# Deeper load rings and whole attention rows in the last stage, and row gathers two routed phases ahead

## The diff under test

In the last stage `ys_b`, `y1_b`, `y2_b` and `at_b` have three buffers, the product and the output are built in place in two `s_b` buffers, and the gate is taken in place in `ys_b`. SP requests `at_b`, `y1_b` and `y2_b` of step h+3 ahead of its wait for step h's output, `ys_b` of h+3 and `xr_b` of h+2 behind it; the first attention rows, the bias and one `xr_b` are requested once the shared stage is done. `satt_scr` is laid out so that a row of `at_b` is one piece of 4 KB where it was four of 1 KB. ACT rearranges the rows of steps 0 and 1 inside the last routed block, PE begins step 0 without waiting for that block's copies, and DVE sums the experts one step ahead. In the routed stage POOL requests `xg` of block b+1 in the pass that stores block b-3 and loads block b's weights, ahead of those loads; before it requested `xg` of block b there, behind the first of the eight loads.

```diff
-    satt_dram = scratch("satt_scr", [H, NST, 128, ST])
+    satt_dram = scratch("satt_scr", [H, 128, NST * ST])
...
+    at_b = [sbuf(f"at_b{i}", [128, HID], BF16, c4) for i in range(3)]
+    bo_sb = sbuf("bo_sb", [128, HID], F32, c4)
+    xr_b = [sbuf("xr_b0", [128, HID], F32, c4)]
     c4.close()
-    bo_sb = sbuf("bo_sb", [128, HID], F32)
-    y1_b = [sbuf(f"y1_b{i}", [128, HID], F32) for i in range(2)]
-    y2_b = [sbuf(f"y2_b{i}", [128, HID], F32) for i in range(2)]
-    ys_b = [sbuf(f"ys_b{i}", [128, HID], F32) for i in range(2)]
-    xr_b = [sbuf(f"xr_b{i}", [128, HID], F32) for i in range(2)]
-    at_b = [sbuf(f"at_b{i}", [128, HID], BF16) for i in range(2)]
+    y1_b, y2_b, ys_b = [], [], []
+    for i in range(2):
+        y1_b.append(sbuf(f"y1_b{i}", [128, HID], F32))
+        y2_b.append(sbuf(f"y2_b{i}", [128, HID], F32))
+        ys_b.append(sbuf(f"ys_b{i}", [128, HID], F32))
+    y1_b.append(sbuf("y1_b2", [128, HID], F32))
+    y2_b.append(sbuf("y2_b2", [128, HID], F32))
     at_c = [sbuf(f"at_c{i}", [128, HID], BF16) for i in range(2)]
-    sg_b = sbuf("sg_b", [128, HID], F32)
-    s_b = sbuf("s_b", [128, HID], F32)
-    o_b = [sbuf(f"o_b{i}", [128, HID], F32) for i in range(2)]
+    ys_b.append(sbuf("ys_b2", [128, HID], F32))
+    s_b = [sbuf(f"s_b{i}", [128, HID], F32) for i in range(2)]
+    xr_b.append(sbuf("xr_b1", [128, HID], F32))
...
-            dst = bass.AP(satt_dram.tensor, st * 128 * ST,
-                          [[ST, 128], [NST * 128 * ST, H], [1, ST]])
+            dst = bass.AP(satt_dram.tensor, st * ST,
+                          [[NST * ST, 128], [NST * 128 * ST, H], [1, ST]])
...
+        def at_load(h):
+            if h >= 3:
+                y.wait_ge(a_at, h - 2)
+            y.dma_start(out=at_b[h % 3][:], in_=satt_dram[h]).then_inc(d_at[h % 3], 16)
+
+        def xr_load(h):
+            if h >= 2:
+                y.wait_ge(v_o, 2 * (h - 1))
+            y.dma_start(out=xr_b[h % 2][:],
+                        in_=xs_d[h * 128:(h + 1) * 128, :]).then_inc(d_xr[h % 2], 16)
+
+        def y_load(h):
+            if h >= 3:
+                y.wait_ge(v_z, 2 * (h - 2))
+            rows = slice(h * 128, (h + 1) * 128)
+            rows2 = slice(TC + h * 128, TC + (h + 1) * 128)
+            y.dma_start(out=y1_b[h % 3][:], in_=y_dram[rows, :]).then_inc(d_y1[h % 3], 16)
+            y.dma_start(out=y2_b[h % 3][:], in_=y_dram[rows2, :]).then_inc(d_y2[h % 3], 16)
+
+        def ys_load(h):
+            if h >= 3:
+                y.wait_ge(v_o, 2 * (h - 2) - 1)
+            y.dma_start(out=ys_b[h % 3][:],
+                        in_=ysh_dram[h * 128:(h + 1) * 128, :]).then_inc(d_ys[h % 3], 16)
+
+        y.wait_ge(p_shd, NG * 4)
+        y.wait_ge(d_ysh[0], 16 * NG // 2)
+        y.wait_ge(d_ysh[1], 16 * NG // 2)
+        for h in range(3):
+            at_load(h)
+        y.dma_start(out=bo_sb[:], in_=bass.AP(bo_d.tensor, 0, [[0, 128], [1, HID]])
+                    ).then_inc(d_bo, 16)
+        xr_load(0)
+        y.wait_ge(p_used, NBLK * USE)
+        ys_load(0)
+        ys_load(1)
         y.wait_ge(d_y[0], 16 * HALF)
         y.wait_ge(d_y[1], 16 * HALF)
-        y.dma_start(out=bo_sb[:], in_=bass.AP(bo_d.tensor, 0, [[0, 128], [1, HID]])
-                    ).then_inc(d_bo, 16)
-        y.wait_ge(d_ysh[0], 16 * NG // 2)
-        y.wait_ge(d_ysh[1], 16 * NG // 2)
+        y_load(0)
+        y_load(1)
+        xr_load(1)
+        ys_load(2)
+        y_load(2)
         for h in range(H):
-            rows = slice(h * 128, (h + 1) * 128)
-            if h >= 2:
-                y.wait_ge(v_z, 2 * (h - 1))
-                y.wait_ge(v_o, 2 * (h - 1))
-                y.wait_ge(a_at, h - 1)
-            y.dma_start(out=ys_b[h % 2][:], in_=ysh_dram[rows, :]).then_inc(d_ys[h % 2], 16)
-            y.dma_start(out=y1_b[h % 2][:], in_=y_dram[rows, :]).then_inc(d_y1[h % 2], 16)
-            y.dma_start(out=y2_b[h % 2][:],
-                        in_=y_dram[TC + h * 128:TC + (h + 1) * 128, :]).then_inc(d_y2[h % 2], 16)
-            y.dma_start(out=xr_b[h % 2][:], in_=xs_d[rows, :]).then_inc(d_xr[h % 2], 16)
-            ap = bass.AP(satt_dram.tensor, h * NST * 128 * ST,
-                         [[ST, 128], [128 * ST, NST], [1, ST]])
-            y.dma_start(out=at_b[h % 2][:], in_=ap).then_inc(d_at[h % 2], 16)
-            if h >= 1:
-                y.wait_ge(v_o, 2 * h)
-                y.dma_start(out=out_d[(h - 1) * 128:h * 128, :],
-                            in_=o_b[(h - 1) % 2][:]).then_inc(d_out, 16)
-        y.wait_ge(v_o, 2 * H)
-        y.dma_start(out=out_d[(H - 1) * 128:H * 128, :],
-                    in_=o_b[(H - 1) % 2][:]).then_inc(d_out, 16)
-        y.wait_ge(d_out, 16 * H)
+            if h + 3 < H:
+                at_load(h + 3)
+                y_load(h + 3)
+            y.wait_ge(v_o, 2 * (h + 1))
+            y.dma_start(out=out_d[h * 128:(h + 1) * 128, :],
+                        in_=s_b[h % 2][:]).then_inc(d_out[h % 2], 16)
+            if h + 3 < H:
+                ys_load(h + 3)
+            if h + 2 < H:
+                xr_load(h + 2)
+        y.wait_ge(d_out[0], 16 * H // 2)
+        y.wait_ge(d_out[1], 16 * H // 2)
...
         for b in [1] + list(range(3, NBLK)):
             if b >= 3:
                 y_store(b - 3)
+            if 3 <= b < NBLK - 1:
+                gather(b + 1)
             if b == NBLK - 1:
-                gather(b)
                 for c in range(4):
                     g.wait_ge(p_used, (NBLK - 3) * USE + 2 * c + 2)
                     g.dma_start(out=slot[0][:, c * 8192:(c + 1) * 8192],
@@ -517,8 +551,8 @@
                 y_store(NBLK - 3)
             for c in range(8):
                 ex_load(b, c)
-                if c == 0 and 3 <= b < NBLK - 1:
-                    gather(b)
+            if b == 1:
+                gather(3)
         y_store(NBLK - 2)
         y_store(NBLK - 1)
...
-        t.wait_ge(v_y, NBLK * 2)
-        t.wait_ge(a_y, NBLK * 2)
+        t.wait_ge(v_xT, NBLK * 2)
         t.wait_ge(v_hT, NBLK * 2)
         for h in range(H):
             t.wait_ge(a_at, h + 1)
+            if h == 1:
+                t.wait_ge(v_y, NBLK * 2)
+                t.wait_ge(a_y, NBLK * 2)
...
+            if b == NBLK - 1:
+                s.wait_ge(p_xT, 2 * NBLK)
+                at_copy(0)
+                at_copy(1)
...
-        at_copy(0)
         for h in range(H):
-            if h + 1 < H:
-                at_copy(h + 1)
             s.wait_ge(v_z, 2 * (h + 1))
-            if h >= 1:
-                s.wait_ge(v_o, 2 * h - 1)
-            s.activation(out=sg_b[:], in_=ys_b[h % 2][:], func=AF.Silu).then_inc(a_silu, 1)
+            s.activation(out=ys_b[h % 3][:], in_=ys_b[h % 3][:], func=AF.Silu).then_inc(a_silu, 1)
+            if h + 2 < H:
+                at_copy(h + 2)
...
+        def z_sum(h):
+            i = h % 3
+            v.wait_ge(d_ys[i], 16 * (h // 3 + 1))
+            v.wait_ge(d_y1[i], 16 * (h // 3 + 1))
+            v.scalar_tensor_tensor(ys_b[i][:], y1_b[i][:], p1[:, h:h + 1], ys_b[i][:],
+                                   ALU.mult, ALU.add).then_inc(v_z, 1)
+            v.wait_ge(d_y2[i], 16 * (h // 3 + 1))
+            v.wait_ge(v_z, 2 * h + 1)
+            v.scalar_tensor_tensor(ys_b[i][:], y2_b[i][:], p2[:, h:h + 1], ys_b[i][:],
+                                   ALU.mult, ALU.add).then_inc(v_z, 1)
+
+        z_sum(0)
         v.wait_ge(d_bo, 16)
         for h in range(H):
             i = h % 2
-            v.wait_ge(d_ys[i], 16 * (h // 2 + 1))
-            v.wait_ge(d_y1[i], 16 * (h // 2 + 1))
-            v.scalar_tensor_tensor(ys_b[i][:], y1_b[i][:], p1[:, h:h + 1], ys_b[i][:],
-                                   ALU.mult, ALU.add).then_inc(v_z, 1)
-            v.wait_ge(d_y2[i], 16 * (h // 2 + 1))
-            v.wait_ge(v_z, 2 * h + 1)
-            v.scalar_tensor_tensor(ys_b[i][:], y2_b[i][:], p2[:, h:h + 1], ys_b[i][:],
-                                   ALU.mult, ALU.add).then_inc(v_z, 1)
+            if h + 1 < H:
+                z_sum(h + 1)
             v.wait_ge(p_wo, h + 1)
-            if h >= 1:
-                v.wait_ge(v_o, 2 * h - 1)
+            if h >= 2:
+                v.wait_ge(d_out[i], 16 * (h // 2))
             for n in range(4):
                 c = slice(n * 512, (n + 1) * 512)
-                v.tensor_add(s_b[:, c], pb[i * 4 + n][:, 0:512], bo_sb[:, c]).then_inc(v_s, 1)
+                v.tensor_add(s_b[i][:, c], pb[i * 4 + n][:, 0:512], bo_sb[:, c]).then_inc(v_s, 1)
             v.wait_ge(v_s, 4 * (h + 1))
             v.wait_ge(a_silu, h + 1)
-            if h >= 2:
-                v.wait_ge(d_out, 16 * (h - 1))
-            v.tensor_mul(o_b[i][:], s_b[:], sg_b[:]).then_inc(v_o, 1)
+            v.tensor_mul(s_b[i][:], s_b[i][:], ys_b[h % 3][:]).then_inc(v_o, 1)
             v.wait_ge(v_o, 2 * h + 1)
             v.wait_ge(d_xr[i], 16 * (h // 2 + 1))
-            v.tensor_add(o_b[i][:], o_b[i][:], xr_b[i][:]).then_inc(v_o, 1)
```

(33 more changed lines are left out.)

## The program it belongs to

```python
xn = _layernorm(x)
# attention (linear, over random features), bf16 work in the kernel
q, k, v = xn @ Wq.T + bq, xn @ Wk.T + bk, xn @ Wv.T + bv   # 16 query heads, 8 key/value heads, D = 128
q, k = q * cos + rotate_half(q) * sin, k * cos + rotate_half(k) * sin
phi = lambda z: concat([sin(z_unit @ R.T), cos(z_unit @ R.T)]) / sqrt(F)
s = (phi(q) @ (phi(k).T @ v)).reshape(b, s, HID) @ Wo.T + bo
# mixture of experts: 2 shared, 16 routed of which each token takes 2
shared = sum_e gelu(xn @ Wsh_up[e]) @ Wsh_down[e]
gate   = top-2 softmax probabilities of xn @ W_router
routed = sum_e (gelu(xn @ Wrt_up[e]) * gate[:, e]) @ Wrt_down[e]
x = x + s * silu(shared + routed)
```

## Where the time went without the edit

| what | value |
|---|---|
| time, median of 3 runs | 3194.05 us (3181.84 to 3396.9) |
| profiled execution: its time | 3187.38 us |
| profiled execution: span of the slowest core | 3186.3 us |
| spans of the 8 cores | 3118.5 to 3186.3 us |
| busy in the span: PE, DVE, ACT, POOL | 70%, 28%, 23%, 26% |
| routed stage | about 1624 to 2701 us |
| last stage | about 2701 us to the end |
| DMA transfers that PE's chain of waits goes through most: `xg` gathers, `at_b` loads | 14.1%, 7.1% of the span |

### Profiler output for the unedited kernel

How to read it: one execution, slowest core, us unless ns; L and a number is a source line. 1 busy time by engine, 2 the same in 40 slices (tenths; PEclk the granted TensorE clock), 3 DMA queues, 4 the chain that set the end, 5 groups by cost and what they waited for, 6 DMA issues and landing times.

```text
span 3186.3 us, 32881 instructions; the slowest of 8 cores (3118.5 to 3186.3 us)
## 1 busy us (share of the span) xinstructions
PE 2229.6 (70%) x10723; PEld 1045.2 (33%) x10882; DVE 899.1 (28%) x1469; ACT 726.3 (23%) x1004; POOL 815.0 (26%) x865
## 2 busy tenths in 40 slices
PE   2338797997963169999967777777777776545555
PEld 2223343443421024444433333333333332212222
DVE  4552055463676100000011111111111111334434
ACT  3451154453644011111101101001101000221221
POOL 0001252433535100001134444434444442000000
PEclk9999997998955579999989988888888888777777
DMA  9877775765700772012767888877888876655554
GB/s 252 289 231 145 142 129 104 129 106 127 118 27 4 144 147 80 27 53 73 156 138 160 170 175 175 170 168 162 172 174 175 171 165 148 215 196 211 179 190 172
DMA packets 146643, 475.44 MB, mean 149 GB/s; under 512 B 58544, under 2 KB 75696, under 8 KB 106928
## 3 DMA queue, kind: packets, MB, share of 16 engines
q0 software_dynamic: 92176, 278.42, 45.4%
q1 hardware_dynamic: 54304, 194.90, 18.0%
HBM read 1144.69 MB, written 118.10 MB: 396 GB/s over the span
## 4 chain that ended last, share of the span: by engine, by line
PE 41%; DMA 30%; another core or an unknown queue 9%; issue 7%; DVE 6%; ACT 4%; SPq 2%; DVEq 1%; POOL 0%; ACTq 0%; POOLq 0%
DMA xg<-xtm_scr,tokix 14%; PE pb L572 13%; PE pb L744 7%; DMA at_b<-satt_scr 7%; PE pb L683 7%; PE pb L702 7%; DMA x_tm<-xs 2%; DMA x_tm<-x 2%; DMA slot<-wex,widx_i 2%; DMA xn_st<-xT_scr 2%; PE pb L637 1%; DVE st_bn L933 1%; PE pb L723 1%; DVE o_b L1169 1%
## 5 line engine op out<-in xcount | busy, mean ns | idle before, releaser
L486 POOL DMA_INDIRECT slot<-wex,widx_i x384 | 383.7, 999 | 655.6 <-PE pb L744 473.8
L572 PE MATMUL pb<-xn_st,wbuf 128*128 128x512 bf16 x2048 | 470.5, 385 | 50.9 <-DMA xn_st<-xT_scr 46.7
L744 PE MATMUL pb<-slot,hT 128*128 128x512 bf16 x1489 | 393.7, 426 | 109.8 <-DVE hT L1137 95.8
L761 PE MATMUL pb<-slot,at_c 128*128 128x512 bf16 x1003 | 253.5, 416 | 220.9 <-ACT at_c L910 219.3
L723 PE MATMUL pb<-slot,xgT 128*128 128x512 bf16 x1504 | 341.8, 382 | 25.4 <-DMA slot<-wex,widx_i 22.6
L572 PEld LDWEIGHTS pb<-xn_st,wbuf 128*128 128x128 bf16 x2048 | 201.8, 99 | 299.7 <-issue 69.2
L683 PE MATMUL pb<-xT_sh,slot 128*128 128x512 bf16 x1024 | 224.4, 382 | 94.4 <-DMA xT_sh<-xT_scr 94.4
L744 PEld LDWEIGHTS pb<-slot,hT 128*128 128x128 bf16 x1536 | 161.7, 107 | 327.4 <-issue 194.3
L1137 DVE COPY hT<-pb 128x512 bf16<-128x512 bf16 x96 | 38.1, 422 | 717.4 <-PE pb L733 349.0
L761 PEld LDWEIGHTS pb<-slot,at_c 128*128 128x128 bf16 x1024 | 106.8, 105 | 367.7 <-issue 268.8
L702 PE MATMUL pb<-slot,hT_sh 128*128 128x512 bf16 x1000 | 219.7, 379 | 4.8 <-ACT hT_sh L877 3.7
(11 more groups left out here) (138 smaller groups left out, 2317.0 us busy)
## 6 DMA issues: line engine op xcount, KB each, us to landing
wbuf<-wq POOLq DMA_DIRECT2D x64, 512.0 KB, 6.2
y_b<-y_scr SPq DMA_DIRECT2D x32, 1024.0 KB, 11.9
x_tm<-xs SPq DMA_DIRECT2D x16, 1024.0 KB, 9.3
xT_scr<-xT_st SPq DMA_DIRECT2D x32, 512.0 KB, 4.8
x_tm<-x SPq DMA_DIRECT2D x16, 1024.0 KB, 8.2
wbuf<-wk POOLq DMA_DIRECT2D x32, 512.0 KB, 6.2
wbuf<-wv POOLq DMA_DIRECT2D x32, 512.0 KB, 6.1
slot<-wex POOLq DMA_DIRECT2D x16, 1024.0 KB
```

Of the source, the lines that this page charges most:

```text
L486: g.indirect_dma_start(out=slot[e][:, c * 4096:(c + 1) * 4096], out_offset=None, in_=wex_d, element_offset=c * 128 * 4096, in_offset=bass. ...
L572: mm = t.matmul(pb[j % 2][:, 0:ST], wbuf[j % 3][:, kc * 128:(kc + 1) * 128], bass.AP(xn_st, kc * 128, [[KCN * ST, 128], [HID, 4], [1, 128] ...
L744: mm = t.matmul(pb[4 + n][:, 0:512], hT[b % 2][:, dc * 128:(dc + 1) * 128], slot[e][:, w:w + 512], start=(dc == 0), stop=(dc == DCN - 1))
L761: mm = t.matmul(pb[h % 2 * 4 + n][:, 0:512], at_c[h % 2][:, kc * 128:(kc + 1) * 128], slot[0][:, w:w + 512], start=(kc == 0), stop=(kc == ...
```

## Forecast, written ahead of the run

Two stages were taken to wait for DMA requested late; afterwards the routed stage fits its work into 58 us and transfers bound last-stage steps. 3194 - 120 (gathered rows) - 170 (last stage) = 2904, put at 2905 us, range 2850 to 2980.

## Timing with the edit

The edit saved 8.9% of the run time.

The changed kernel took 2919.97 us, the median of 4 runs (2901.12 to 3128.19), and the kernel before 3203.93 us, the median of 4 (3181.84 to 3396.9; the first three of them are the 3194.05 us that the prediction starts from). The ratio is 0.9115 with a 95% interval of 0.9017 to 0.9213: faster by 8.9%. Some executions of any kernel here run with a lower clock on one die; the highest values above are such, and ratios leave them out. The profiled execution took 2926.85 us; its cores spanned 2818.8 to 2925.8 us.

A forecast was written before the change was run, and what follows sets the result against it.

The forecast's parts named there:

- Waits for gathered rows, 120 of 138 us gained: Routed stage: PE stood 138.0 us in 14 waits for rows requested behind an 8 MB weight load; 120 us counted as gained.
- The transfers of three blocks, taken as 53 us: Routed stage: DMA engines busy 0.79 of the stage, about 53 us of each 67, so transfers fit into 58 us.
- PE's own work in three blocks, taken to be under 58 us: Routed stage: without the waits for gathered rows, PE's own work in each 67 us period fits into 58 us.
- Last stage, 10.6 us in each of 16 steps: Last stage: loads three steps ahead take the round trip off the path; steps fall from 30.3 to 19.7 us, saving 170 us.
- PE and DVE do not bind the step: Last stage: transfers bound the step at 17.6 to 19.6 us; PE needs 16.9 us and DVE under 12.
- The way to no gain, DMA that slows with the demand: Both stages: shared memory slows DMA, late weights cancel the gather's gain, last-stage steps need 28 to 30 us; about 3170 us; within 2%: 0.02.

The follow-up runs named there:

- the four variants: Kernel before with early gathers alone, 0.9854; changed kernel with gathers put back, 0.94, with 1 KB attention rows, 0.9112, with residual rows loaded for two steps only, 0.9223.

## Looking back

### Why the prediction was right

The main cause of the 8.9% is that both stages had put a load behind work that it did not depend on, and that the change took both round trips off the path. With the early gathers alone the routed stage took 1025.1 us instead of 1122.7 (mean of the 8 cores) and the last stage stayed at 475.8; with the new last stage alone, that stage took 285.2 us instead of 473.5 and the routed stage stayed at 1125.8. With both, the saving is 97.5 + 190.7 = 288 us, against 284 us in the medians.

The prediction was 3194 - 120 - 170 = 2904, put at 2905 us, in a range of 2850 to 2980; the kernel took 2919.97 us. Both round trips left the path as forecast, but the two terms were off by 20 us each, in opposite directions, so that the sum came within 15 us is in part luck.

- **Waits for gathered rows, 120 of 138 us gained.** The waits went, all of them, but 97.5 us came of it (104 us on the die whose cores next waited for weights, 91 us on the other, compared with the like die before). The step that failed was that PE's work and the transfers of three blocks both fit into 58 us, with the last weights landing about when PE would reach them. Neither fitted. Three blocks took 61.8 us after (mean of the cores, middle of the stage), where they took 69.3 before.
- **The transfers of three blocks, taken as 53 us.** That was the DMA share of the whole stage, 0.79, times 67 us, and the share of the whole stage counts its thin ends. In three whole blocks of the same core the share was 0.82 of 68.3 us before, 56 us, and 1.00 of 60.6 us after; as means of the cores, 57.4 and 58.9 us for the same 11.6 MB. So on one die PE waited 142 to 149 us for weights where it had waited for rows. With a quarter of the weights left out, the stage fell from at least 1010 us to 879 us on two of these cores and to 951 and 955 us on two that had a lower clock.
- **PE's own work in three blocks, taken to be under 58 us.** On the other die PE stood some 2.7 us in each block after its transposes (127.3 us in 47 waits on core 1, the slowest) and a block took mostly 20.5 us, 61.6 us for three: as long as the transfers take on the first die. It was in the trace before too, on the very core that the prediction read (95.8 us in 48 waits; blocks of 20.4 us without any wait for rows), and the prediction left it out.
- **Last stage, 10.6 us in each of 16 steps.** The round trip from a step's output to the next loads was the right mechanism, and the steps gave nearly what was forecast: 29.0 us before and 17.7 after, 11.3 us in each of 15 steps, 168.8 us in all. Both lengths were read high (30.3 and 19.7 us were forecast); the 19.7 came from one burst of transfers (5.77 MB in 19.6 us, 294 GB/s), where the queue that never empties moved 335 GB/s. The term that was missing is the start of the stage: PE stood 26.6 us between the last routed product and the first product of the last stage, and 0.2 us after the change, which requests and rearranges the first attention rows ahead. The tail grew by 4.5 us, so 190.7 us and not 170. Which parts of the new last stage the steps' gain needs was not tested one by one.
- **PE and DVE do not bind the step.** Right: the DMA share is 1.00 in the stage, and with 1.05 MB a step fewer to load the stage fell by 33.7 us. PE is close behind: on one core it was then busy 138 of 140 us. The 4 KB attention rows, of which the prediction counted nothing, are worth 3 to 5 us of the stage: with pieces of 1 KB it took 288.2 us, with 4 KB 282.8 to 285.4 in three profiles.
- **The way to no gain, DMA that slows with the demand.** At most a small size of it is seen: 57.4 us of DMA time for three routed blocks before and 58.9 after, for the same bytes. In the last stage the rate rose from 200 to 335 GB/s.

What stays open: why PE's completion reaches the other engines late on one die, or whether PE itself ends later there than its records say. No run isolated it. Nor was the changed kernel timed beside the four variants: two of them, which leave the routed stage as in the changed kernel, had routed stages of 1040 and 1056 us as means of the cores, not 1025, most of the excess on the die with the late completions (cores of up to 1080 and 1123 us).

### What to carry to other kernels

When several kinds of transfers share one queue, read for each wait what was requested ahead of it: a small load that is needed soon belongs ahead of the large one, and this alone made the routed stage 97 us shorter, mean of the cores (47 us by the slowest core's time). After such a wait is gone, the next limit may be the busy time of the DMA engines; take it from whole periods in the middle of a stage (56 us on the core that was read), since the share of the whole stage is too low by its ends (it gave 53 us). If a core shows a second wait in every block, count it in the engine's own work, though it is hidden behind the first today. If a loop stores its result and only then asks for its next inputs, give it a ring deep enough to ask before, and ask for the first inputs before the stage begins (26 us of the 191 here); the size of pieces mattered little beside that (3 to 5 us). On eight cores compare the length of the stage on every core, since the slowest core's time can hide a gain that all cores show.

### What the runs showed of the hardware

- In every profile the cores of one die wait in most blocks of the routed stage between PE's transposes and the copy that follows them, and those of the other hardly do (10 to 30 us in all). Before, it was cores 4 to 7 (93 to 104 us, against 13 to 17 us); after, cores 0 to 3 (124 to 133 us, against 12 to 17 us); in the five other profiles, cores 4 to 7. The timeline of such a block, on core 1 after, and of a block without it, on core 4 after:

```profile
2269.96 0.87 PE L767 MATMUL pb<-id_sb,hb 128*128 128x128 bf16 x8
...
2273.37 0.76 DVE L1174 COPY hT<-pb 128x512 bf16<-128x512 bf16 x2 [12.07 <-remote]
2273.94 8.75 PE L778 MATMUL pb<-slot,hT 128*128 128x512 bf16 x32 [3.11 <-DVE hT L1174]
```

```profile
2053.55 0.87 PE L767 MATMUL pb<-id_sb,hb 128*128 128x128 bf16 x8
2054.11 0.91 DVE L1174 COPY hT<-pb 128x512 bf16<-128x512 bf16 x2 [9.22 <-PE pb L767]
2054.68 7.07 PE L778 MATMUL pb<-slot,hT 128*128 128x512 bf16 x31 [0.26 <-DVE hT L1174]
```

  DVE starts 2.5 us after the recorded end of the transposes (2270.83 to 2273.37) where it otherwise starts before that end. The profile models the ends of matmuls, so it can't tell a late signal from a late end; and it names the releaser of this wait "remote", while by the program only PE's transposes are still awaited. After it the products that follow take 8.75 us in place of 7.07; after the pause the granted clock of that core was 0.54 to 0.61 (2274 to 2278 us), in good part the lower of its two levels. The wait is not a matter of one engine: with the residual loads left out, ACT and POOL on core 5, which both waited for the same products of PE, started 3.5 us and more late too (2213.07 and 2213.68 us, products recorded to end by 2209.6 us). The granted clock was 1.00 up to there.
- The wait was larger in the profiles with early gathers: 93 to 104 us a core in the two profiles without them, 98 to 151 in the changed kernel, with the gathers alone and with pieces of 1 KB, 156 to 179 with a quarter of the weight bytes gone (one profile, on another chip). In the profile without the residual loads it was 69 to 174 us, and there two cores of a die took 1122 us for a routed stage that is some 1025 us otherwise. What makes it larger is not shown.
- Each of the eight cores kept up 322 to 345 GB/s in the last stage (windows of 185 us) with all 16 DMA engines busy, and the rate hardly changed when one of six tensors was left out (333 and 324 GB/s on two cores).
